# Row 0's side work on ScalarE, POOL and VectorE in another order, shared's first rounding behind silu, and the expert's number loaded without a bounds check

## The chip, the cores and the metric

One core of a Trainium2 chip runs the kernel. The metric is the device time of one execution in microseconds (us). Inside the core, TensorE multiplies matrices, VectorE, ScalarE and POOL (GpSimd) work on vectors, and SyncE (SP) issues most of the loads and all of the stores. Every engine runs its own instructions in the order in which they are written; semaphores tie the engines together.

## The reference

Eight rows, each with 256 positions of 128 channels, pass through two layers that pick their weights per row.

```python
# layer 0, the expert is the argmax of cond_8's row
expert = jnp.argmax(opcode_onehot, axis=-1)
up   = einsum('bsd,bhd->bsh', x, W_up[expert]) + b_up[expert]        # h = 256
gate = einsum('bsd,bhd->bsh', x, W_gate[expert]) + b_gate[expert]
x = x + einsum('bsh,bdh->bsd', silu(up) * gate, W_down[expert]) + b_down[expert]
# layer 1, the top two of eight experts by softmax(cond_8), weights normalised, and a shared one
mlp(x, g, u, d) = einsum('bsi,ih->bsh', gelu_tanh(x @ g) * (x @ u), d)   # i = 512
x = x + w0 * mlp(x, expert0) + w1 * mlp(x, expert1) + mlp(x, shared)
```

All of it is float32.

## The kernel before

**Split products.** A float32 operand is split into a rounded part (`hi`, type fp32r) and a rest (`lo`, value minus `hi`). A product is then three matmuls into one PSUM bank: hi*hi, lo*hi and hi*lo (lines 759, 760 and 763). Only layer 0 of rows 0 and 1 multiplies plain float32 (`up0_first`, `gate0_first_rows`, `down0_first`), because its weights have just arrived. So every weight that is used from then on needs a rounding on ScalarE (`round_...`, a CAST into `w_hi`) and a subtraction on POOL (`rest_...`, a TENSOR_TENSOR into `w_lo`). Weights go by pieces: `W0_PIECES` of layer 0 are gate and up (512 columns) and down (256); `W1_PIECES` of layer 1 are gate and up (1024 columns) and down (512). For row 0 the 1024 columns come in two halves (`round_w1_first` for the first expert, `round_w1_second` for the second one), and the shared weights in three parts (`round_shared(0)` to `round_shared(2)`).

**Rounds.** Layer 1 of a row is six rounds: shared, first expert and second expert, each in two halves of 256 hidden columns. Here they are numbered through, round n = 6 * row + step. In a round TensorE makes a gate bank and an up bank (`up1`, 12 matmuls), ScalarE takes gelu of the gate bank, VectorE multiplies it with the up bank (`product`, which also applies the mixing weight), ScalarE rounds the result (`round_h`), VectorE subtracts (`rest_h`), and TensorE multiplies with the down weights (`down1`, 6 matmuls). TensorE's order is written out in `layer1`: `up1` of round n+2, then `down1` of round n. After step 1 it does layer 0's up and gate of the row two ahead (`up0`, 12 matmuls), after step 5 that row's down (`down0`, 6 matmuls).

**Side work.** What belongs to the row two ahead, or to the next row's weights, is slotted between the rounds by a table of steps (`W0_AT`, `W1_AT`, `TANH_AT`, `SILU_AT` and others, lines 57 to 65). In row 0 much of it is exceptional (`first=True`), since the weights only arrive then.

**Start.** SyncE reads the expert's number out of `top_i` with `value_load(..., min_val=0, max_val=E - 1)` (line 273) before each load of expert weights. ScalarE runs exp, rounds the shared gate and up half (`round_shared(0)`), loads the table for silu, takes silu of row 0, loads the gelu table, and goes on to the roundings and to row 1's tanh (`half_tanh(1)`). On TensorE six constant matmuls (`keep_warm`) stand ahead of row 0's first matmul (line 782). VectorE's work after round 1's product includes `rest_x(2)` (line 689), a subtraction of two SBUF operands, x minus its rounded part, which `up0(2)` needs.

Of the kernel before, what the change touches and what calls it, by code (L numbers as in the profile page):

```python
# [70 lines left out]
def program(nc, x_t, cond, w0_packed, w1_packed, shared_packed, out_t):  # L71
    ctx = ExitStack()
    with ctx:
# [184 lines left out]
        @block.sync  # L258
        def _(sp):
            sp.dma_start(route_sb[:, :], cond.rearrange("(b e) -> b e", e=E)).then_inc(route_loaded, 16)  # L260

            def load_shared(n):
                lo, hi = SHARED_PIECES[n]
                sp.dma_start(w1_raw[0][0][:, lo:hi], shared_packed[:, lo:hi]).then_inc(shared_loaded[n], 16)

            def load_x(n):
                lo, hi = X_PIECES[n]
                sp.dma_start(x[:, lo * S:hi * S], x_piece(n)).then_inc(x_loaded[n], 16)

            def expert_of(b, k):  # L270

                sp.wait_ge(routed, 1)
                return sp.value_load(top_i[b:b + 1, k:k + 1], min_val=0, max_val=E - 1)  # L273

            def load0(b):

                if b >= W0_RING:
                    sp.wait_ge(x1_done, b - W0_RING + 1)
                sp.dma_start(raw0(b)[:, :], w0_of(expert_of(b, 0))).then_inc(w0_loaded[b % W0_RING], 16)

            def load0_first(expert):

                w = w0_of(expert)
                sp.dma_start(raw0(0)[:, 0:GATE0], w[:, 0:GATE0]).then_inc(w0_in_loaded, 16)
                sp.dma_start(raw0(0)[:, GATE0:W0], w[:, GATE0:W0]).then_inc(w0_loaded[0], 16)

            def load1(b, k):

                if b >= 2:
                    sp.wait_ge(w1_split[k][1], b - 1)  # L290
                expert = expert_of(b, k - 1)
                sp.dma_start(w1_raw[k][b % 2][:, :],
                             w1_packed[bass.ds(expert, 1), :, :].rearrange("e p n -> (e p) n")
                             ).then_inc(w1_loaded[k][b % 2], 16)
# [24 lines left out]
            load1(1, 2)  # L319
            for b in range(B):  # L320
                if b + 2 < B:
                    load1(b + 2, 1)
                if b:
                    store(b - 1)
                if b + 2 < B:
                    load1(b + 2, 2)
                if b + 2 + AHEAD < B:
                    load0(b + 2 + AHEAD)
            store(B - 1)
            sp.wait_ge(stored, 16 * B)  # L330
# [3 lines left out]
        def _(pool):  # L334
# [27 lines left out]
            def rest_w1_second(n):  # L362
                lo, hi = W1_FIRST[n]
                pool.wait_ge(w1_hi_second[n], 1)
                nc.gpsimd.tensor_tensor(w1_lo[2][:, lo:hi], w1_raw[2][0][:, lo:hi], w1_hi[2][:, lo:hi].bitcast(F32),
                                        ALU.subtract).then_inc(w1_second_split[n], 1)
# [24 lines left out]
                nc.gpsimd.tensor_tensor(row(x1_lo, b), row(x1, b), row(x1_hi, b).bitcast(F32),  # L391
                                        ALU.subtract).then_inc(x1_lo_done, 1)

            def layer1(b, odd, first=False, with0=True, last=False, residual=True):

                pieces = b * len(W1_AT) + len(W1_AT) - 2
                for s in range(STEPS):
                    if first and s == 1:
                        rest_w1_second(1)
                        rest_x1(1)  # L400
                        rest_w1(*W1_AT[0][:2], pieces, 0)
                    if s in W0_AT and with0 and not (first and s == 0):
                        rest_w0(b + AHEAD, W0_AT[s])
                    if s in W1_AT and not (first and s < 2):
                        k, n, ahead = W1_AT[s]
                        if not ahead or not last:
                            rest_w1(k, n, pieces + sorted(W1_AT).index(s), (odd + ahead) % 2)
                    if s == BIAS_AT and with0 and not first:
                        halve_bias(b + AHEAD)
                    if s == X_LO_AT and residual and not first:  # L410
                        rest_x1(b + 1)
                    if s == SIGMOID_AT and with0 and not first:
                        sigmoid(b + AHEAD)
                    if s == X_AT and b + AHEAD + 1 < B:
                        rest_x(b + AHEAD + 1)
# [9 lines left out]
            rest_w0(AHEAD, 0)  # L425
            rest_w1_second(0)
            rest_w1(1, 1, 1, 0)
            layer1(0, 0, first=True)
            for b in range(1, B):
                layer1(b, b % 2, with0=b + AHEAD < B, last=b == B - 1, residual=b < B - 1)  # L430

# [2 lines left out]
        def _(act):  # L434
# [86 lines left out]
            def layer1(b, odd, first=False, with0=True, last=False, residual=True):  # L521

                for s in range(STEPS):
                    if last and s == STEPS - 2:
                        round_h(b * STEPS + s, s)
                        gelu(b * STEPS + s + 1, s + 1, HALF)
                    elif last and s == STEPS - 1:
                        round_h(b * STEPS + s, s, HALF)
                    else:
                        gelu(b * STEPS + s + 1, (s + 1) % STEPS)  # L530
                        round_h(b * STEPS + s, s)
                    if first and s == 0:
                        round_w1_first(1)
                        round_x(AHEAD)
                    if s == ROUND_AT and with0:
                        round_h0(b + AHEAD)
                    if first and s == 1:
                        round_w0(AHEAD, 0)
                        round_w1_second(0)
                        round_w1(0, 0, 1, 1, first=True)  # L540
                    elif first and s == 2:
                        round_w1_second(1)
                        round_w1(0, 0, 2, 1, first=True)
                    elif s in W1_AT and not (first and s == 0):
                        k, n, ahead = W1_AT[s]
                        if not ahead or not last:
                            round_w1(b + ahead, (odd + ahead) % 2, k, n)
                    if s in W0_AT and with0 and not (first and s == 0):
                        round_w0(b + AHEAD, W0_AT[s])
                    if s == TANH_AT and with0:  # L550
                        half_tanh(b + AHEAD)
                    if s == X_HI_AT and residual:
                        round_x1(b + 1)
                    if s == X_AT and b + AHEAD + 1 < B:
                        round_x(b + AHEAD + 1)

            act.wait_ge(top_d_done, 1)
            nc.scalar.activation(top_e[:, :, :], top_d[:, :, :], ACT.Exp).then_inc(top_e_done, 1)
            round_shared(0)
            act.wait_ge(zeroed, 1)  # L560
            nc.scalar.activation(table_out[:, 0:1], table_in[:, :], ACT.Silu)
            silu(0)
            nc.scalar.activation(table_out[:, 1:2], table_in[:, :], ACT.Gelu_apprx_tanh)
            round_shared(1)
            half_tanh(1)
            round_w1_first(0)
            round_shared(2)
            gelu(0, 0)
            layer1(0, 0, first=True)
            for b in range(1, B):  # L570
                layer1(b, b % 2, with0=b + AHEAD < B, last=b == B - 1, residual=b < B - 1)
# [3 lines left out]
        def _(dve):  # L575
# [127 lines left out]
            def layer1(b, odd, first=False, residual=True, with0=True, last=False):  # L703

                for s in range(STEPS):
# [20 lines left out]
                            residual0(b + 1)  # L726
                    if first and s == TANH_AT:
                        sigmoid(AHEAD)
                        silu(AHEAD)
                    if with0:  # L730
                        if s == SILU_AT and not first:
                            silu(b + AHEAD)
                        if s == PRODUCT_AT:
                            product0(b + AHEAD)
                        if s == REST_AT:
                            rest_h0(b + AHEAD)
# [237 lines left out]
```

## Time and profile before

| | |
|---|---|
| runs | 127.74, 128.15 and 128.03 us, median 128.03 us |
| profiled execution | 128.52 us, of which the profile's span is 126.7 us |
| TensorE busy | 123.0 us of the span |
| ScalarE, VectorE, POOL busy | 100.7, 90.9 and 87.2 us |
| granted TensorE clock | 1.000 over the whole span |
| HBM traffic | 147 GB/s over the span |

The profile gives start and length of every instruction on each engine. A row of a timeline reads: start in us, length in us, engine, line, operation, what it writes and what it reads, count; in brackets the idle time before it and who ended it. PE is TensorE's matmul, PEld its weight load, SPq SyncE's queue. The 1.8 us between the span and the execution's own time lie around the kernel.

### The profile page before, as it was taken

The numbers are of one execution on the slowest core, as the hardware profiler recorded it, in microseconds if no ns is written. First come the engines' busy times: TensorE is split into PE (matmuls) and PEld (weight loads), VectorE is DVE, ScalarE is ACT, GpSimd is POOL, SyncE is SP. The second block draws the span as 40 slices with busy tenths as digits, with TensorE's granted clock in tenths as the row PEclk, the third lists the DMA queues.
The fourth block names the chain that finished last, engine by engine and source line by source line (L and its number), as shares of the span: only waits on it lengthen the run. The fifth ranks groups of instructions, "written<-read, shape, count | busy, mean of one in ns | idle before, by whom it ended". The sixth has DMA issues, their size and how long they took to land.

```text
span 126.7 us, 2835 instructions
## 1 busy us (share of the span) xinstructions
PE 123.0 (97%) x1008; PEld 117.6 (93%) x1008; DVE 90.9 (72%) x176; ACT 100.7 (79%) x188; POOL 87.2 (69%) x77
## 2 busy tenths in 40 slices
PE   7999999999999999999999999999999999999991
PEld 2369989899999999999999999999999999999991
DVE  1757784997739974698639975698639975758591
ACT  4687889998689877998779976998769965985660
POOL 0314689999978976698787986698766971597000
PEclk9999999999999999999999999999999999999999
DMA  2799997674396038800793029400790010001001
GB/s 43 248 298 344 412 419 311 240 248 142 89 319 258 3 56 307 305 0 0 213 326 130 0 33 328 184 0 0 189 319 35 5 44 2 0 0 44 3 0 41
DMA packets 5792, 18.82 MB, mean 148 GB/s; under 512 B 658, under 2 KB 1810, under 8 KB 5778
## 3 DMA queue, kind: packets, MB, share of 16 engines
q1 hardware_dynamic: 5632, 18.37, 42.6%
q10 hardware_dynamic: 146, 0.26, 0.5%
q8 instruction: 8, 0.13, 0.5%
q14 instruction: 6, 0.05, 0.1%
HBM read 17.58 MB, written 1.05 MB: 147 GB/s over the span
## 4 chain that ended last, share of the span: by engine, by line
PE 79%; DMA 5%; DVE 5%; ACT 3%; issue 3%; SPq 3%; DVEq 0%
PE up_ps L759 10%; PE up_ps L760 10%; PE up_ps L763 10%; PE gate_ps L759 8%; PE gate_ps L760 8%; PE gate_ps L763 8%; PE out_ps L759 8%; PE out_ps L763 8%; PE out_ps L760 8%; DMA w_raw<-shared 4%; DVE h_lo_apart L696 1%; DMA route_sb<-cond 1%; SPq L273 1%; ACT gelu_h L492 1%; DVE h_first L648 1%
## 5 line engine op out<-in xcount | busy, mean ns | idle before, releaser
L353 POOL TENSOR_TENSOR w_lo<-w_raw,w_hi 128x512 fp32r<-128x512 f32 (+1 forms) x30 | 54.0, 1818 | 10.6 <-ACT w_hi L463 10.5
L680 DVE SCALAR_TENSOR_TENSOR up_ps<-gelu_h,mix,up_ps 128x512 f32<-128x512 f32 x31 | 23.4, 754 | 23.2 <-PE up_ps L763 22.1
L492 ACT ACTIVATE gelu_h<-gate_ps 128x512 f32<-128x512 f32 (+1 forms) x49 | 28.8, 593 | 10.9 <-PE gate_ps L763 10.5
L759 PE MATMUL gate_ps<-x_hi,w_hi 128*128 128x256 f32 x107 | 29.8, 279 | 0.0
L760 PE MATMUL gate_ps<-x_hi,w_lo 128*128 128x256 f32 x107 | 29.6, 277 | 0.0
L763 PE MATMUL gate_ps<-x_lo,w_hi 128*128 128x256 f32 x107 | 29.6, 277 | 0.0
L763 PE MATMUL up_ps<-x_lo,w_hi 128*128 128x256 f32 x107 | 29.6, 277 | 0.0
L759 PE MATMUL up_ps<-x_hi,w_hi 128*128 128x256 f32 x107 | 29.6, 277 | 0.0
L760 PE MATMUL up_ps<-x_hi,w_lo 128*128 128x256 f32 x107 | 29.6, 277 | 0.0
L696 DVE TENSOR_TENSOR h_lo<-up_ps,h_hi 128x512 fp32r<-128x512 f32 x42 | 28.7, 684 | 0.1
L463 ACT CAST w_hi<-w_raw 128x512 fp32r<-128x512 f32 (+1 forms) x30 | 25.0, 834 | 1.9 <-PE out_ps L763 1.8
L499 ACT CAST h_hi<-up_ps 128x512 fp32r<-128x512 f32 x42 | 24.5, 584 | 0.6 <-DVE up_ps L680 0.4
L763 PE MATMUL out_ps<-h_lo,w_hi 128*128 128x256 f32 x86 | 24.0, 279 | 0.0
L759 PE MATMUL out_ps<-h_hi,w_hi 128*128 128x256 f32 x86 | 23.9, 278 | 0.0
L760 PE MATMUL out_ps<-h_hi,w_lo 128*128 128x256 f32 x86 | 23.8, 277 | 0.0
L759 PEld LDWEIGHTS gate_ps<-x_hi,w_hi 128*128 128x128 f32 x107 | 20.1, 188 | 0.3 <-POOL w_lo L359 0.2
L760 PEld LDWEIGHTS gate_ps<-x_hi,w_lo 128*128 128x128 f32 x107 | 20.2, 188 | 0.0
L760 PEld LDWEIGHTS up_ps<-x_hi,w_lo 128*128 128x128 f32 x107 | 20.2, 188 | 0.0
L763 PEld LDWEIGHTS up_ps<-x_lo,w_hi 128*128 128x128 f32 x107 | 20.1, 188 | 0.0
L763 PEld LDWEIGHTS gate_ps<-x_lo,w_hi 128*128 128x128 f32 x107 | 20.1, 188 | 0.0
L759 PEld LDWEIGHTS up_ps<-x_hi,w_hi 128*128 128x128 f32 x107 | 20.1, 188 | 0.0
L341 POOL TENSOR_TENSOR w_lo<-w_raw,w_hi 128x512 fp32r<-128x512 f32 (+1 forms) x12 | 12.1, 1010 | 6.6 <-ACT w_hi L454 6.6
(104 smaller groups left out, 204.8 us busy)
## 6 DMA issues: line engine op xcount, KB each, us to landing
w_raw<-w SPq DMA_DIRECT2D x15, 768.0 KB, 4.7
w_raw<-w SPq DMA_DIRECT2D x7, 386.5 KB, 4.5
out_t<-x SPq DMA_DIRECT2D x8, 128.0 KB, 4.6
w_raw<-shared SPq DMA_DIRECT2D x3, 256.0 KB, 4.0
w_raw<-w SPq DMA_DIRECT2D x2, 256.0 KB, 3.3
w_raw<-w SPq DMA_DIRECT2D x1, 512.0 KB, 6.2
x<-x_t SPq DMA_DIRECT2D x1, 512.0 KB, 7.9
x<-x_t ACTq DMA_DIRECT2D x1, 256.0 KB, 3.6
```

The source lines that it names most:

```text
L273: return sp.value_load(top_i[b:b + 1, k:k + 1], min_val=0, max_val=E - 1)
L341: nc.gpsimd.tensor_tensor(w0_lo[:, cols], raw0(b)[:, lo:hi], w0_hi[:, cols].bitcast(F32), ALU.subtract).then_inc(w0_lo_done, 1)
L353: nc.gpsimd.tensor_tensor(w1_lo[k][:, lo:hi], w1_raw[k][odd][:, lo:hi], w1_hi[k][:, lo:hi].bitcast(F32), ALU.subtract).then_inc(w1_split[k ...
L463: nc.scalar.copy(w1_hi[k][:, lo:hi], w1_raw[k][odd][:, lo:hi]).then_inc(w1_hi_done, 1)
L492: nc.scalar.activation(gelu_h[s % H_RING][:, cols], gate1_ps[s % GATE_RING][:, cols], ACT.Gelu_apprx_tanh).then_inc(gelu_done, 1)
L499: nc.scalar.copy(h_hi[slot(n)][:, cols], h_at(s, parts)[:, cols]).then_inc(h_hi_done, 1)
L648: nc.vector.scalar_tensor_tensor(chunk(h0_at(b), c), gate0_at(b, c), bias0(b, C0 + c), chunk(silu0[b == 1], c), ALU.add, ALU.mult).then_in ...
L680: ins = nc.vector.scalar_tensor_tensor(h_at(s, parts)[:, cols], gelu_h[r][:, cols], mix[:, bass.ds(b * TOP_K + k - 1, 1)], up, ALU.mult, A ...
L696: nc.vector.tensor_tensor(h_lo[r][:, cols], h_at(s, parts)[:, cols], h_hi[r][:, cols].bitcast(F32), ALU.subtract).then_inc(h_lo_done, 1)
L759: nc.tensor.matmul(out, w_hi, m_hi, start=start, stop=False)
L760: nc.tensor.matmul(out, w_lo, m_hi, start=False, stop=False)
L763: return nc.tensor.matmul(out, w_hi, m_lo, start=False, stop=stop)
```

## The change

SyncE loads the expert's number without a check at run time:

```diff
-                return sp.value_load(top_i[b:b + 1, k:k + 1], min_val=0, max_val=E - 1)
+                expert = sp.value_load(top_i[b:b + 1, k:k + 1])
+                return nc.s_assert_within(expert, 0, E - 1,
+                                          skip_runtime_bounds_check_because="max_index numbers the E places of a row")
```

ScalarE's start, and its side work of row 0, which a list of its own now sets step by step:

```diff
             nc.scalar.activation(top_e[:, :, :], top_d[:, :, :], ACT.Exp).then_inc(top_e_done, 1)
-            round_shared(0)
             act.wait_ge(zeroed, 1)
             nc.scalar.activation(table_out[:, 0:1], table_in[:, :], ACT.Silu)
             silu(0)
+            round_shared(0)
...
             round_w1_first(0)
+            gelu(0, 0)
             round_shared(2)
-            gelu(0, 0)
...
+                        if first and s == 0:
+                            round_w1_first(1)
                         round_h(b * STEPS + s, s)
-                    if first and s == 0:
-                        round_w1_first(1)
-                        round_x(AHEAD)
+                    if first:
+                        beside_first(s)
+                        continue
...
+            def beside_first(s):
+                if s == 0:
+                    round_x(AHEAD)
+                    round_w0(AHEAD, 0)
+                elif s == 1:
+                    round_w1_second(0)
+                    round_w1(0, 0, 1, 1, first=True)
+                    round_x1(1)
+                elif s == 2:
+                    round_w1_second(1)
+                    half_tanh(AHEAD)
+                elif s == 3:
+                    round_w1(0, 0, 2, 1, first=True)
+                    round_w0(AHEAD, 1)
+                elif s == 4:
+                    round_w1(1, 1, 1, 0)
+                else:
+                    round_h0(AHEAD)
+                    round_w1(1, 1, 2, 0)
+                    round_x(AHEAD + 1)
```

In row 1, step 0, ScalarE now takes `round_w0(3, 0)` and both down pieces of row 1 (`round_w1(1, 1, 1, 1)` and `round_w1(1, 1, 2, 1)`). POOL follows: `rest_x(3)` goes behind the two subtractions of 1024 columns, `rest_w1(1, 1, ...)` of row 1 to row 1's step 0. On VectorE, `silu(AHEAD)` of row 0 moves from step 2 to step 3:

```diff
                     if first and s == TANH_AT:
                         sigmoid(AHEAD)
-                        silu(AHEAD)
                     if with0:
-                        if s == SILU_AT and not first:
+                        if s == SILU_AT:
                             silu(b + AHEAD)
```

ScalarE at the start, from the exp to the second shared rounding; `table_out` is a dummy that brings a function table in. Before:

```order
L558 ACTIVATE top_e<-top_d 128x64
L519 CAST w1_hi0<-w1_raw0_0 128x512
L561 ACT_TABLE_LOAD
L561 ACTIVATE table_out<-table_in 128x1
L471 ACTIVATE silu0_0<-up0_ps,w0_raw0 128x256
```

and now:

```order
L585 ACTIVATE top_e<-top_d 128x64
L587 ACT_TABLE_LOAD
L587 ACTIVATE table_out<-table_in 128x1
L477 ACTIVATE silu0_0<-up0_ps,w0_raw0 128x256
L477 ACTIVATE silu0_0<-gate1_ps0,w0_raw0 128x256
L525 CAST w1_hi0<-w1_raw0_0 128x512
```

The rounding of the shared weights stands behind both silu instructions. ScalarE around rounds 0 to 2, from the first expert's first rounding on; `h1_hi_apart` is round 0's rounded product. Before:

```order
L508 CAST w1_hi1<-w1_raw1_0 128x512
L519 CAST w1_hi0<-w1_raw0_0 128x512
L492 ACTIVATE gelu_h1_0<-gate1_ps0 128x512
L492 ACTIVATE gelu_h1_1<-gate1_ps1 128x512
L499 CAST h1_hi_apart<-up1_ps0 128x512
L508 CAST w1_hi1<-w1_raw1_0 128x512
L442 CAST x_hi<-x 128x256
L492 ACTIVATE gelu_h1_2<-gate1_ps0 128x512
L499 CAST h1_hi1<-up1_ps1 128x512
L454 CAST w0_hi<-w0_raw2 128x512
```

and now:

```order
L514 CAST w1_hi1<-w1_raw1_0 128x512
L498 ACTIVATE gelu_h1_0<-gate1_ps0 128x512
L525 CAST w1_hi0<-w1_raw0_0 128x512
L498 ACTIVATE gelu_h1_1<-gate1_ps1 128x512
L514 CAST w1_hi1<-w1_raw1_0 128x512
L505 CAST h1_hi_apart<-up1_ps0 128x512
L448 CAST x_hi<-x 128x256
L460 CAST w0_hi<-w0_raw2 128x512
L498 ACTIVATE gelu_h1_2<-gate1_ps0 128x512
L505 CAST h1_hi1<-up1_ps1 128x512
```

Round 0's gelu stands ahead of the last shared rounding, the first expert's second rounding ahead of round 0's `round_h`, and row 2's `round_w0` ahead of round 2's gelu. VectorE around round 3, from row 2's sigmoid on. Before:

```order
L625 TENSOR_SCALAR sigmoid0<-tanh0 128x512
L633 SCALAR_TENSOR_TENSOR silu0_0<-up0_ps,w0_raw2,sigmoid0 128x256 x2
L696 TENSOR_TENSOR h1_lo_apart<-up1_ps0,h1_hi_apart 128x512
L680 SCALAR_TENSOR_TENSOR up1_ps1<-gelu_h1_1,mix,up1_ps1 128x512
L680 SCALAR_TENSOR_TENSOR up1_ps2<-gelu_h1_2,mix,up1_ps2 128x512
```

and now:

```order
L652 TENSOR_SCALAR sigmoid0<-tanh0 128x512
L723 TENSOR_TENSOR h1_lo_apart<-up1_ps0,h1_hi_apart 128x512
L707 SCALAR_TENSOR_TENSOR up1_ps1<-gelu_h1_1,mix,up1_ps1 128x512
L660 SCALAR_TENSOR_TENSOR silu0_0<-up0_ps,w0_raw2,sigmoid0 128x256 x2
L707 SCALAR_TENSOR_TENSOR up1_ps2<-gelu_h1_2,mix,up1_ps2 128x512
```

Silu stands behind round 3's `rest_h` and round 4's product. On TensorE no instruction moves. On SyncE the pair of instructions behind each of the 23 loads of `top_i` is gone.

## Rows read from the trace of the kernel before

**Rows 1.** The page, busy us by engine (share of the span) and instructions
```profile
PE 123.0 (97%) x1008; PEld 117.6 (93%) x1008; DVE 90.9 (72%) x176; ACT 100.7 (79%) x188; POOL 87.2 (69%) x77
```

**Rows 2.** The chain that ended last, 3.0 to 3.9 us: start, us, what
```profile
3.07 0.18 SPq L273
...
3.52 0.35 SPq L284
```

**Rows 3.** Line 284 alone, row 0's first weights: issue to landing
```profile
DMA to landing us min/median/max: 2.2/2.2/2.2
```

**Rows 4.** TensorE's weight loads in order of time, row 0's first
```profile
5.88 0.30 PEld L782 LDWEIGHTS up_ps<-x,w_raw 128*128 128x128 f32 x2 [0.87 <-issue]
```

**Rows 5.** ScalarE in order of time, the first silu
```profile
6.68 0.47 ACT L471 ACTIVATE silu<-up_ps,w_raw 128x256 f32<-128x256 f32 x1
```

**Rows 6.** TensorE's weight loads in order of time, two with idle time before them
```profile
16.63 0.19 PEld L759 LDWEIGHTS gate_ps<-x_hi,w_hi 128*128 128x128 f32 x1 [0.22 <-POOL w_lo L359]
...
24.18 0.19 PEld L759 LDWEIGHTS out_ps<-h_hi_apart,w_hi 128*128 128x128 f32 x1 [0.34 <-DVE h_lo_apart L696]
```

**Rows 7.** TensorE's matmuls in order of time, at the places where starts lie apart
```profile
16.34 0.28 PE L763 MATMUL out_ps<-h_lo_apart,w_hi 128*128 128x256 f32 x1
16.63 0.39 PE L759 MATMUL gate_ps<-x_hi,w_hi 128*128 128x256 f32 x1
...
18.17 0.38 PE L759 MATMUL out_ps<-h_hi,w_hi 128*128 128x256 f32 x1
...
23.76 0.28 PE L763 MATMUL up_ps<-x_lo,w_hi 128*128 128x256 f32 x1
24.18 0.39 PE L759 MATMUL out_ps<-h_hi_apart,w_hi 128*128 128x256 f32 x1
```

**Rows 8.** TensorE's matmuls, last ones of the gate banks of rounds 0 and 1
```profile
11.60 0.28 PE L763 MATMUL gate_ps<-x_lo,w_hi 128*128 128x256 f32 x1
...
12.73 0.28 PE L763 MATMUL gate_ps<-x_lo,w_hi 128*128 128x256 f32 x1
```

**Rows 9.** ScalarE in order of time, 12.6 to 15.5 us
```profile
12.68 1.08 ACT L492 ACTIVATE gelu_h<-gate_ps 128x512 f32<-128x512 f32 x2
14.11 0.59 ACT L499 CAST h_hi_apart<-up_ps 128x512 fp32r<-128x512 f32 x1 [0.34 <-DVE up_ps L684]
14.59 0.62 ACT L508 CAST w_hi<-w_raw 128x512 fp32r<-128x512 f32 x1
15.11 0.40 ACT L442 CAST x_hi<-x 128x256 fp32r<-128x256 f32 x1
```

**Rows 10.** POOL in order of time, 5 to 17 us
```profile
5.29 1.26 POOL L347 TENSOR_TENSOR w_lo<-w_raw,w_hi 128x512 fp32r<-128x512 f32 x1 [4.86 <-ACT w_hi L519]
8.85 0.22 POOL L378 TENSOR_SCALAR half_bup<-w_raw 128x2 f32<-128x2 f32 x1 [2.29 <-DMA w_raw<-w]
...
15.29 1.28 POOL L359 TENSOR_TENSOR w_lo<-w_raw,w_hi 128x512 fp32r<-128x512 f32 x1 [0.96 <-ACT w_hi L508]
16.54 0.39 POOL L378 TENSOR_SCALAR half_bup<-w_raw 128x2 f32<-128x2 f32 x1
```

**Rows 11.** VectorE in order of time, 5.6 to 16.9 us
```profile
5.69 0.90 DVE L617 TENSOR_TENSOR rw_n<-rw,row_b 128x16 f32<-128x16 f32 x1
...
14.77 0.68 DVE L696 TENSOR_TENSOR h_lo_apart<-up_ps,h_hi_apart 128x512 fp32r<-128x512 f32 x1
15.37 0.68 DVE L684 TENSOR_TENSOR up_ps<-gelu_h,up_ps 128x512 f32<-128x512 f32 x1
15.96 0.89 DVE L689 TENSOR_TENSOR x_lo<-x,x_hi 128x256 fp32r<-128x256 f32 x1
```

**Rows 12.** TensorE's busy time and matmuls (x) in two stretches
```profile
25.00:44.00 19.00, 19.00 (x164) 1.00 0.53 179
46.00:65.00 19.00, 19.00 (x170) 1.00 0.55 170
```

**Rows 13.** ScalarE in order of time, round 8's gelu
```profile
30.83 0.60 ACT L492 ACTIVATE gelu_h<-gate_ps 128x512 f32<-128x512 f32 x1 [0.27 <-PE gate_ps L763]
```

More of the change, by code:

```diff
@@ L392, in rest_x1, with layer1 @@
                                         ALU.subtract).then_inc(x1_lo_done, 1)
-            def layer1(b, odd, first=False, with0=True, last=False, residual=True):
+            def layer1(b, odd, with0=True, last=False, residual=True):
                 pieces = b * len(W1_AT) + len(W1_AT) - 2
                 for s in range(STEPS):
[L398 to L402, printed above, removed]
+                    if s in W0_AT and with0:
                         rest_w0(b + AHEAD, W0_AT[s])
-                    if s in W1_AT and not (first and s < 2):
+                    if b == 1 and s == 0:
+                        rest_w1(*W1_AT[STEPS - 1][:2], pieces - 1, 1)
+                    if s in W1_AT:
                         k, n, ahead = W1_AT[s]
@@ L407, in layer1 @@
                             rest_w1(k, n, pieces + sorted(W1_AT).index(s), (odd + ahead) % 2)
-                    if s == BIAS_AT and with0 and not first:
+                    if s == BIAS_AT and with0:
                         halve_bias(b + AHEAD)
-                    if s == X_LO_AT and residual and not first:
+                    if s == X_LO_AT and residual:
                         rest_x1(b + 1)
-                    if s == SIGMOID_AT and with0 and not first:
+                    if s == SIGMOID_AT and with0:
                         sigmoid(b + AHEAD)
@@ L427, in _ @@
             rest_w1(1, 1, 1, 0)
-            layer1(0, 0, first=True)
+            rest_w1_second(1)
+            rest_x1(1)
+            rest_w1(2, 1, 2, 0)
+            rest_w0(AHEAD, 1)
+            rest_w1(1, 0, 3, 1)
+            rest_w1(2, 0, 4, 1)
+            rest_x(AHEAD + 1)
             for b in range(1, B):
@@ L530, in layer1 @@
                         gelu(b * STEPS + s + 1, (s + 1) % STEPS)
+                        if first and s == 0:
+                            round_w1_first(1)
                         round_h(b * STEPS + s, s)
-                    if first and s == 0:
-                        round_w1_first(1)
-                        round_x(AHEAD)
+                    if first:
+                        beside_first(s)
+                        continue
                     if s == ROUND_AT and with0:
                         round_h0(b + AHEAD)
[L537 to L544, printed above, removed]
+                    if s in W0_AT and with0 and b == 1:
+                        round_w0(b + AHEAD, W0_AT[s])
+                    if b == 1 and s == 0:
+                        round_w1(1, 1, *W1_AT[STEPS - 1][:2])
+                    if s in W1_AT:
                         k, n, ahead = W1_AT[s]
@@ L547, in layer1 @@
                             round_w1(b + ahead, (odd + ahead) % 2, k, n)
-                    if s in W0_AT and with0 and not (first and s == 0):
+                    if s in W0_AT and with0 and b > 1:
                         round_w0(b + AHEAD, W0_AT[s])
```

## The prediction

> **What bounds the kernel now.** I read the page first, then the chain of waits, then each engine in order of time over the first 32 us. TensorE is busy for 123.0 of 126.7 us [rows 1]. From row 0's first matmul at about 5.9 us to the end it is one long queue, so only two things can change the time: when its work begins, and the holes in it. The holes all lie in row 0. One at 16.63 waits for POOL's `rest_w1_first(1)`, one at 24.18 for VectorE's `rest_h` of round 3 [rows 6], and a smaller one at 18.17 waits for `rest_h` of round 1 [rows 7]. A matmul behind a hole also lasts 0.38 or 0.39 us instead of 0.28, and its follower starts that much later, so a hole costs its width plus 0.11 us. At 16.63: 16.63 - 16.34 = 0.29 between starts where 0.11 is usual, so 0.18 + 0.11 = 0.29 us. At 24.18: 0.42 - 0.11 + 0.11 = 0.42 us. At 18.17 the start is some 0.06 late, so 0.17 us. Together 0.88 us: this and the start are what the change can reach.
>
> **The check.** Behind the first load of `top_i` stand two instructions that go. The longer one takes 0.18 us [rows 2]; with the short one and the gaps around both it is 0.29 us. The first weights are issued 0.29 us earlier, row 1's (two checks) some 0.55, later ones more. The first weights land at 3.52 + 2.2 = 5.72 [rows 2, 3], and TensorE's load starts at 5.88, which the trace puts down to its own issue and not to the DMA [rows 4]. If the six constant matmuls ahead held it, the earlier landing gives nothing; if the landing did, at most 0.2 us, as those matmuls still have to drain. I take 0.1. The other 22 checks hide: SyncE then waits for POOL or sits far ahead of use.
>
> **Silu first.** A rounding of this size takes 0.62 us [rows 9] and stood ahead of silu's table load, so ScalarE is ready at about 6.06 instead of 6.68 [rows 5]. But silu also needs TensorE's banks, and the first is done some 0.7 us behind the matmul that follows the load at 5.88 [rows 4], that is, just before 6.68; the second bank follows some 0.4 later, as silu's second half does. Hence 0 to 0.1 us beside the DMA's gain; I take 0.05. The shared rounding then ends near 8.0 and POOL's subtraction (1.3 us) near 9.4, more than a microsecond ahead of round 0 at 10.6: hidden. Start together: g = 0.15 us, range 0 to 0.3.
>
> **The hole at 16.63.** Now gelu of round 0 starts at its bank, 11.60 + 0.28 + 0.04 = 11.92 - g [rows 8], the shared rounding 0.49 behind it (two gelus in 1.08 us [rows 9]) and ends at 13.03, gelu of round 1 starts at 12.73 + 0.32 = 13.05, `round_w1_first(1)` at 13.54, `round_h` at 14.06 (a spacing of 0.52, [rows 9]), `round_x(2)` at 14.54, `round_w0(2, 0)` at 14.85, ending 15.47, all minus g. POOL: `rest_shared(2)` at 13.11, `rest_w1_first(1)` at 14.36 (spacing 1.25, as from 15.29 to 16.54 [rows 10]), ending 15.65. TensorE wants it at 16.4. The hole goes: -0.29.
>
> **What comes in its place.** POOL then runs `halve_bias` at 15.61, a matter of 0.22 us when nothing disturbs it [rows 10], and `rest_w0(2, 0)` at about 15.78, 1.29 us long. In the kernel before, the latter's rounding stood behind the gelu of round 2, and POOL came to it only after `rest_x(2)` was over. VectorE: `rest_h` of round 0 is free at 14.72, product of round 1 at 15.32, and `rest_x(2)` starts at 15.91 (spacings 0.60 and 0.59 [rows 11]). So an operation with two SBUF inputs starts 0.13 us after a long POOL subtraction. The trace shows twice what that means. An operation on 16 columns at 5.69 takes 0.90 us and ends at 6.59, right behind POOL's subtraction of 5.29 to 6.55; and `rest_x(2)` at 15.96 takes 0.89 and ends 0.28 behind the POOL instruction that ends at 16.57 [rows 10, 11]. So it waits for POOL's end: now 17.07 + 0.28 = 17.35, 1.44 us after its start. Behind it on VectorE stand product and `rest_h` of round 1; before, they brought TensorE from 16.85 to 18.17, 1.32 us, so `down1` of round 1 starts at 17.35 + 1.32 = 18.67 - g, where it could have started at about 17.75 - g and did start at 18.17 [rows 7]. This gives +0.50 - g against before, the hole at 16.63 already counted.
> The Trainium skill, page "SBUF — State Buffer", section "Who interferes with whom", has the rule behind it: VectorE with two SBUF inputs and a GpSimd instruction that reads SBUF want one shared pair, whoever comes first holds it for the whole instruction, and the other stands still. Both rows agree with it. By it the sum is as here; were it only a slowdown as long as the old row (0.89 us), `down1` would come 0.55 earlier and the kernel would take about 127.4 us.
>
> **The hole at 24.18.** Silu (0.88 us) leaves the place ahead of round 3's `rest_h`. That operation then waits only for ScalarE, whose gelu of round 4 and `round_h` follow TensorE's gate bank directly: it ends some 0.75 us ahead of need. -0.42. Silu now delays the product of round 5, and `rest_h` of rounds 4 and 5 comes out within 0.05 us of need: 0 to 0.25 us, I take 0.1.
>
> **Sum.** +0.50 - 0.15 - 0.42 + 0.1 = +0.03, within its own accuracy nothing; small holes of the same stretch that I do not list (0.1) go with the rest: -0.08. On the profiled execution 128.52 becomes 128.44; that execution is 0.5 above the median, as one run may be, so I carry the difference to the median: 128.03 - 0.08 = 127.95 us.
>
> **Rivals.** (1) *VectorE gets in first.* The 0.13 us is a difference of two chains of five latencies each. If `rest_x(2)` starts before POOL's subtraction, it takes half a microsecond, `down1` of round 1 is on time, and the holes go for good: -0.88 - 0.15 + 0.1, near -0.93: 127.1 us. For it: if row 2's weights land later than I think, POOL starts later. Against it: loads are issued 0.8 us earlier and ScalarE reaches this rounding at 14.85.
> (2) *ScalarE late in row 1, slower.* In step 0 of row 1 three roundings of 0.52 us each stand ahead of round 8's gelu. Before, gelu came there 0.27 us before its bank was ready [rows 13]; I reckon it now comes about 0.7 us after, of which 0.45 is covered by the slack of round 7's `rest_h`. It decides if gelu of round 8 starts over 0.45 us behind its bank: then up to 0.3 + 0.11 us. With the collision, g = 0 and 0.1 for the tight places: 127.95 + 0.15 + 0.4 = 128.5 us.
> (3) *TensorE's pace changes.* Between 25 and 44 us it starts 164 matmuls where later stretches of the same length have 170 [rows 12], at the same granted clock, without holes; this costs some 0.7 us and I know no cause. If the change removes the stretch, 127.3 us; if it lengthens it, 128.4.
> (4) *No effect at the start:* the check and the table load both hide, g = 0: 128.1 us, inside the forecast.
>
> **How the numbers follow.** The forecast with (4): 0.51. Rival (1): 0.30. Rival (2): 0.11. Rival (3): 0.08, mostly on the fast side. The range must reach to 126.9 for (1) with g = 0.3, and to 128.4 to take in part of (2): 126.9 to 128.4. The likeliest case alone is 127.7 to 128.25. A measurement of this kernel tells 0.3% (0.38 us) from no change: faster than 127.65 is rival (1) and part of (3), 0.37; same 0.50; slower than 128.41 0.13.
>
> **What would show it.** Right: `rest_x(2)` on VectorE lasts over 1.2 us and ends just behind a POOL subtraction of layer 0's weights; TensorE's hole before `down1` of round 1 is 0.8 us or more; none before rounds 3's `down1` and `up1`. Rival (1): `rest_x(2)` under 0.6 us and no hole there. Rival (2): a hole before `down1` of round 7 near 32 us. The start: the first silu at 6.4 to 6.65. Wrong altogether: a hole that waits for a DMA in row 0, since then earlier issue has brought the loads in each other's way.

## The result, and the profile after

The changed kernel takes 128.88 us in the median of 15 runs (128.42 to 130.66), where the kernel before took 128.03 (127.46 to 128.71) beside it. The ratio is 1.005, with a 95% interval of 1.0028 to 1.0072: slower, by 0.4 to 0.9 us. A second timing of the same kernel, `again` below, gave 129.0 against 128.09, ratio 1.0066 [1.004, 1.0093]. The forecast was 127.95, and its range ended at 128.4.

The execution that was profiled with the result ran 1.8 us over the median (130.66 us; its first plain matmuls ran at half pace and layer 1 began at 12.86 us), so the rows of the changed kernel are taken from the profile of `again`: 128.98 us, of which 127.1 are the span. The page's busy times answer to [rows 1]:

```profile
PE 122.8 (97%) x1008; PEld 117.6 (93%) x1008; DVE 90.8 (71%) x176; ACT 100.4 (79%) x188; POOL 87.2 (69%) x77
```

Nobody works more or less than before. The difference lies in where TensorE stands still. POOL, VectorE and then TensorE's weight loads, each in order of time, at the place where [rows 10, 11 and 6] were read:

```profile
13.34 1.30 POOL L349 TENSOR_TENSOR w_lo<-w_raw,w_hi 128x512 fp32r<-128x512 f32 x1
14.59 1.29 POOL L361 TENSOR_TENSOR w_lo<-w_raw,w_hi 128x512 fp32r<-128x512 f32 x1
15.84 0.22 POOL L380 TENSOR_SCALAR half_bup<-w_raw 128x2 f32<-128x2 f32 x1
16.02 1.29 POOL L343 TENSOR_TENSOR w_lo<-w_raw,w_hi 128x512 fp32r<-128x512 f32 x1
...
14.91 0.69 DVE L723 TENSOR_TENSOR h_lo_apart<-up_ps,h_hi_apart 128x512 fp32r<-128x512 f32 x1 [0.57 <-ACT h_hi_apart L505]
15.52 0.69 DVE L711 TENSOR_TENSOR up_ps<-gelu_h,up_ps 128x512 f32<-128x512 f32 x1
16.11 1.48 DVE L716 TENSOR_TENSOR x_lo<-x,x_hi 128x256 fp32r<-128x256 f32 x1
17.52 0.74 DVE L707 SCALAR_TENSOR_TENSOR up_ps<-gelu_h,mix,up_ps 128x512 f32<-128x512 f32 x1
18.18 0.68 DVE L723 TENSOR_TENSOR h_lo<-up_ps,h_hi 128x512 fp32r<-128x512 f32 x1
...
18.91 0.19 PEld L785 LDWEIGHTS out_ps<-h_hi,w_hi 128*128 128x128 f32 x1 [0.87 <-DVE h_lo L723]
```

POOL begins `rest_w0(2, 0)` (line 343) at 16.02, VectorE `rest_x(2)` (line 716) 0.09 us later. POOL ends at 17.31, `rest_x(2)` at 17.59, and round 1's product and `rest_h` come behind it. TensorE stands for 0.87 us ahead of round 1's down. That is the collision that the prediction described, at its place. Idle time shows nowhere else ahead of a layer 1 weight load of row 0; the waits of [rows 6] at 16.63 and 24.18 are gone. Some smaller gaps show only in the spacing of the matmuls:

```profile
17.96 0.28 PE L789 MATMUL up_ps<-x_lo,w_hi 128*128 128x256 f32 x1
18.91 0.39 PE L785 MATMUL out_ps<-h_hi,w_hi 128*128 128x256 f32 x1 [0.67 <-DVE h_lo L723]
19.13 0.28 PE L786 MATMUL out_ps<-h_hi,w_lo 128*128 128x256 f32 x1
...
26.43 0.28 PE L789 MATMUL up_ps<-x_lo,w_hi 128*128 128x256 f32 x1
26.66 0.36 PE L785 MATMUL out_ps<-h_hi,w_hi 128*128 128x256 f32 x1
...
33.56 0.28 PE L789 MATMUL up_ps<-x_lo,w_hi 128*128 128x256 f32 x1
33.72 0.39 PE L785 MATMUL out_ps<-h_hi,w_hi 128*128 128x256 f32 x1
```

A gap is counted here as in the prediction: the distance of the starts less the usual 0.113 us, plus the same for the start behind it. At 18.91 it is 0.84 + 0.11 = 0.95 us, at 26.66 it is 0.20 (down of round 4), at 33.72 some 0.16 (down of round 7), and one of 0.05 lies at 31.52 (down of round 6). Together 1.34 us. The kernel before, counted in the same way in the trace of the prediction, loses 1.01.

### The profile page after: what moved, and what is told of

Same layout as the page of the kernel before. It is cut to its first block, busy times and chain, and to the rows that moved or that the text cites. A ratio compares the mean times of both kernels' runs of the same rounds, so it can differ in the third digit from the quotient of the medians.

```text
span 128.9 us, 2790 instructions
## 1 busy us (share of the span) xinstructions
PE 124.3 (96%) x1008; PEld 118.4 (92%) x1008; DVE 90.8 (70%) x176; ACT 100.4 (78%) x188; POOL 87.2 (68%) x77
## 4 chain that ended last, share of the span: by engine, by line
PE 89%; DMA 3%; DVE 2%; issue 2%; ACT 1%; SPq 0%
PE up_ps L786 10%; PE up_ps L789 10%; PE up_ps L785 10%; PE gate_ps L786 9%; PE gate_ps L789 9%; PE gate_ps L785 9%; PE out_ps L785 9%; PE out_ps L789 9%; PE out_ps L786 8%; DMA w_raw<-w 2%; PE up_ps L808 2%; PE gate_ps L819 1%; DMA route_sb<-cond 1%; PE out_ps L830 1%; PE up_ps L819 1%
## 5 line engine op out<-in xcount | busy, mean ns | idle before, releaser
L355 POOL TENSOR_TENSOR w_lo<-w_raw,w_hi 128x512 fp32r<-128x512 f32 (+1 forms) x30 | 54.0, 1819 | 11.0 <-ACT w_hi L469 10.9
L785 PEld LDWEIGHTS out_ps<-h_hi,w_hi 128*128 128x128 f32 x86 | 16.1, 188 | 1.1 <-DVE h_lo L723 0.9
## 6 DMA issues: line engine op xcount, KB each, us to landing
out_t<-x SPq DMA_DIRECT2D x8, 128.0 KB, 4.8
```

The lines of the kernel that those rows point to most:

```text
L355: nc.gpsimd.tensor_tensor(w1_lo[k][:, lo:hi], w1_raw[k][odd][:, lo:hi], w1_hi[k][:, lo:hi].bitcast(F32), ALU.subtract).then_inc(w1_split[k ...
L785: nc.tensor.matmul(out, w_hi, m_hi, start=start, stop=False)
```

## The experiments

Each timed kernel ran beside the kernel before (whose medians there were 128.09, 127.95 and 128.1 us); ratios are its time over that of the kernel before. The table counts the gaps of every profiled execution as above, over layer 1's first 49 us, to a few hundredths; T0 is the start of layer 1's first matmul, and "down 1" the start of round 1's down, counted from T0. It is worked out from the rows of matmuls in order of time.

| kernel | median us | ratio, 95% interval | T0 | down 1 | gaps, us | the largest of them |
|---|---|---|---|---|---|---|
| before (prediction's trace) | 128.03 | 1 | 10.60 | 7.57 | 1.01 | 0.29 at 16.63, 0.42 at 24.18 |
| before2, before3 | 127.85, 127.65 (one execution each) | | 10.80, 10.63 | 7.23, 7.24 | 0.65, 0.61 | 0.42 at 24.04, 0.43 at 23.82 |
| nocheck | 128.32 | 0.9993 [0.9961, 1.0024] | 11.05 | 7.37 | 0.40 | 0.34 at 24.09 |
| silufirst | 128.0 | 0.9987 [0.9953, 1.0022] | 10.94 | 7.23 | 0.47 | 0.41 at 23.91 |
| silumove | 128.94 | 1.0079 [1.0051, 1.0107] | 11.28 | 7.23 | 1.06 | 0.39 at 24.22, 0.68 at 27.02 |
| again, after3 (the change) | 129.0, 128.95 (one execution) | 1.0066 [1.004, 1.0093] | 10.84, 11.11 | 8.06, 8.09 | 1.34, 1.04 | 0.95 at 18.91, 0.81 at 19.20 |
| order | 129.01 | 1.0061 [1.0033, 1.009] | 11.28 | 8.08 | 1.40 | 0.96 at 19.35 |
| siluback | 129.03 | 1.0077 [1.0049, 1.0105] | 10.57 | 8.07 | 1.40 | 0.96 at 18.64, 0.23 at 33.55 |
| w0back | 128.52 | 1.0045 [1.0024, 1.0066] | 11.11 | 7.38 | 0.61 | 0.54 at 23.05 |
| poolx | 127.85 | 1.0003 [0.9977, 1.0028] | 10.74 | 7.38 | 0.29 | 0.20 at 25.76 |
| poolx_silu | 128.49 | 1.0026 [0.9997, 1.0055] | 13.02 | 7.24 | 0.75 | 0.32 at 32.98 |

Behind the first 400 matmuls from T0 on, all 14 profiles (the one that came with the result included) take 68.35 to 68.38 us to the end of the span. So everything in which executions differ lies before that: T0, the gaps, and the spacing of the other matmuls (these 400 take 46.13 to 46.87 us without their gaps). A single profile fixes none of the three for its kernel. `w0back` shows it: its gaps are those of the kernel before, but its ratio is 1.0045.

### The change again, with a second profile

The changed kernel with no edit.

> The changed kernel itself, once more, for a trace of an execution that did not run over by two microseconds. Theory A (the start): the first weights are issued at 3.24 but land after 5.9 us again, TensorE's first matmul starts after 6.1, and the time is 0.5 to 1 us above before, near 128.8. Theory B (the row-0 order alone): the first matmul starts at 5.9 or earlier, and the loss sits in the hole of 0.7 to 0.9 us ahead of round 1's down, near 20 us.

129.0 us against 128.09. The loss is real, and its largest gap has the place and the releaser that the forecast named (18.91 us, of theory B). The first matmul starts at 5.96, not after 6.1 as theory A had it. But the forecast had +0.03 for start and holes together.

### The three parts apart

`nocheck` is the kernel before with line 273 alone changed:

```diff
-                return sp.value_load(top_i[b:b + 1, k:k + 1], min_val=0, max_val=E - 1)
+                expert = sp.value_load(top_i[b:b + 1, k:k + 1])
+                return nc.s_assert_within(expert, 0, E - 1,
+                                          skip_runtime_bounds_check_because="max_index numbers the E places of a row")
```

> Only the bounds check is gone. Theory A (earlier issue brings the loads in each other's way, and the first weights do not land earlier): 128.3 to 129.0 us, row 0's first matmul not before 5.9, now and then an execution 2 us longer in which the first 20 plain matmuls run at half pace. Theory B: 127.8 to 128.0 us, the check costs nothing and its absence gains up to 0.1.

`silufirst` is the kernel before with the shared rounding behind silu:

```diff
-            round_shared(0)
             act.wait_ge(zeroed, 1)
             nc.scalar.activation(table_out[:, 0:1], table_in[:, :], ACT.Silu)
             silu(0)
+            round_shared(0)
```

> Only the first shared rounding goes behind silu. Both theories: 127.9 to 128.05 us, since silu waits for TensorE's banks; first silu at 6.6, VectorE's 16-column operation near 5.7 back at 0.17 us.

`order` is the changed kernel with these two undone, so that only the order of the side work differs from before.

> Only row 0's and row 1's side work in the new order; check and start as before. Theory A: 127.9 to 128.1 us, what the collision of rest_x(2) with POOL costs is what the two old holes gave. Theory B: 128.5 to 129.0 us, the whole loss. In both rest_x(2) lasts 1.2 to 1.5 us.

The first two do nothing that can be measured (0.9993 and 0.9987), the order carries the whole loss (1.0061 against 1.0066 for everything). `nocheck`'s median stands at theory A's 128.3, but its ratio shows no loss. `silufirst` came out as expected: 128.0 us, first silu at 6.66, and VectorE's operation on 16 columns takes 0.17 us instead of the 0.90 of [rows 11]. In `nocheck`, row 0's first weights are issued at 3.2 instead of 3.5 us, and TensorE's first load comes at 6.03, not earlier than the 5.88 of [rows 4]. A wait for another load appears behind it. TensorE's weight loads of `nocheck` in order of time:

```profile
6.03 0.30 PEld L784 LDWEIGHTS up_ps<-x,w_raw 128*128 128x128 f32 x2 [1.01 <-issue]
...
9.40 0.73 PEld L784 LDWEIGHTS up_ps<-x,w_raw 128*128 128x128 f32 x4 [0.43 <-DMA w_raw<-w]
```

Such a wait does not come from the check's absence: `silufirst`, which has the check, shows one too (0.36 us at 9.30), and `before2`, with no edit at all, one at 6.93:

```profile
6.93 0.30 PEld L793 LDWEIGHTS gate_ps<-x,w_raw 128*128 128x128 f32 x2 [0.34 <-DMA w_raw<-w]
```

Over all profiles, TensorE's first load of the plain weights starts between 5.84 and 6.56. In the six with the check it is always 5.85 to 5.90. In the eight without it, it is 5.84 to 5.93 four times, 6.03 in `nocheck`, and 6.39 to 6.56 three times: `after3` waits until 6.39 for weights that it issued 0.3 us early. The earlier issue brought TensorE's start forward in none of them. Late starts are seen only without the check, which fits theory A, but so few profiles do not show that its absence brings them, and no loss can be measured in `nocheck`.

### The collision taken away

In `poolx` (from the changed kernel) POOL itself does `rest_x(2)`, just ahead of the subtraction that blocked VectorE:

```diff
             halve_bias(AHEAD)
+            pool.wait_ge(x_hi_done, 1)
+            nc.gpsimd.tensor_tensor(row(x_lo, AHEAD), row(x, AHEAD), row(x_hi, AHEAD).bitcast(F32),
+                                    ALU.subtract).then_inc(x_first_lo, 1)
             rest_w0(AHEAD, 0)
...
-                    if first and s == 0:
-                        rest_x(AHEAD)
```

> The changed kernel, but rest_x(2) stands on POOL, between halve_bias(2) and rest_w0(2, 0), instead of on VectorE. Theory C (the wait of rest_x(2) for POOL's subtraction is the loss): the hole of 0.85 us ahead of round 1's down goes, 128.1 to 128.3 us. Theory D (the loss is ScalarE's and VectorE's new order further on, the holes near 26.5 and 33.7 us): still 128.7 us or more, with those holes as wide or wider.

It takes 127.85 us, the same as before (1.0003) and 0.8 us under the changed kernel by the two ratios; theory C had 128.1 to 128.3. POOL, then VectorE of `poolx`, in order of time:

```profile
15.93 0.75 POOL L426 TENSOR_TENSOR x_lo<-x,x_hi 128x256 fp32r<-128x256 f32 x1
16.63 1.29 POOL L343 TENSOR_TENSOR w_lo<-w_raw,w_hi 128x512 fp32r<-128x512 f32 x1
...
15.48 0.69 DVE L714 TENSOR_TENSOR up_ps<-gelu_h,up_ps 128x512 f32<-128x512 f32 x1
16.26 0.76 DVE L710 SCALAR_TENSOR_TENSOR up_ps<-gelu_h,mix,up_ps 128x512 f32<-128x512 f32 x1
16.93 0.68 DVE L726 TENSOR_TENSOR h_lo<-up_ps,h_hi 128x512 fp32r<-128x512 f32 x1
```

Round 1's product starts at 16.26 instead of 17.52, and TensorE has no gap ahead of round 1's down, which comes 7.38 us behind T0 instead of 8.06. One operation moved to another engine gives back the whole loss: the collision is its cause. It also shows the limit of the change: with the collision gone nothing is gained against the kernel before that the timing can tell.

`w0back` keeps `rest_x(2)` on VectorE and lets POOL's subtraction come later, since ScalarE's rounding for it goes back by one step:

```diff
                 if s == 0:
                     round_x(AHEAD)
-                    round_w0(AHEAD, 0)
                 elif s == 1:
+                    round_w0(AHEAD, 0)
                     round_w1_second(0)
```

> The changed kernel, but ScalarE rounds row 2's first layer-0 piece only behind round 1's round_h, as before, so POOL's subtraction of it starts about 1.2 us later. Theory C: rest_x(2) finds POOL free, lasts 0.45 to 0.6 us, no hole ahead of round 1's down, 128.1 to 128.4 us. Theory D: 128.7 us or more whatever rest_x(2) does.

VectorE, POOL and TensorE's weight loads of `w0back`:

```profile
16.44 0.42 DVE L716 TENSOR_TENSOR x_lo<-x,x_hi 128x256 fp32r<-128x256 f32 x1
...
16.12 0.22 POOL L380 TENSOR_SCALAR half_bup<-w_raw 128x2 f32<-128x2 f32 x1
17.76 1.29 POOL L343 TENSOR_TENSOR w_lo<-w_raw,w_hi 128x512 fp32r<-128x512 f32 x1 [1.42 <-ACT w_hi L460]
...
23.05 0.19 PEld L785 LDWEIGHTS gate_ps<-x_hi,w_hi 128*128 128x128 f32 x1 [0.46 <-POOL w_lo L367]
```

Undisturbed, the same `rest_x(2)` takes 0.42 us, and the gap ahead of round 1's down is gone. But POOL stands for 1.42 us and is late by that for everything behind: a new gap of 0.54 us lies at 23.05, where TensorE waits for a rest of row 0's second expert. This order trades the collision for an idle POOL. Its time (128.52 us, ratio 1.0045) lies between, 0.1 above what theory C had and below theory D. But the gaps of this profile are in sum no more than those of the kernel before. It is longer by a later T0 and a wider spacing, which traces of other kernels have as well, so where the 0.6 us of the ratio lie is not shown.

### Silu alone

`silumove` is the kernel before with VectorE's `silu(2)` a step later, and nothing else:

```diff
                     if first and s == TANH_AT:
                         sigmoid(AHEAD)
-                        silu(AHEAD)
                     if with0:
-                        if s == SILU_AT and not first:
+                        if s == SILU_AT:
```

> The kernel before with one edit: VectorE takes silu(2) a step later, behind round 4's product. Both theories: the hole of 0.34 to 0.42 us ahead of round 3's down goes and one of 0 to 0.25 us comes near 26.5 us: 127.75 to 128.0 us.

Missed: 128.94 us, as slow as the whole change. ScalarE, VectorE, weight loads, then matmuls of `silumove`:

```profile
21.63 0.48 ACT L479 ACTIVATE tanh<-up_ps,half_bup 128x256 f32<-128x256 f32 x1
21.98 0.42 ACT L442 CAST x_hi<-x 128x256 fp32r<-128x256 f32 x1
22.28 0.62 ACT L492 ACTIVATE gelu_h<-gate_ps 128x512 f32<-128x512 f32 x1
22.77 0.60 ACT L499 CAST h_hi_apart<-up_ps 128x512 fp32r<-128x512 f32 x1
...
23.48 0.69 DVE L696 TENSOR_TENSOR h_lo_apart<-up_ps,h_hi_apart 128x512 fp32r<-128x512 f32 x1 [0.77 <-ACT h_hi_apart L499]
24.08 0.75 DVE L680 SCALAR_TENSOR_TENSOR up_ps<-gelu_h,mix,up_ps 128x512 f32<-128x512 f32 x1
24.74 0.87 DVE L633 SCALAR_TENSOR_TENSOR silu<-up_ps,w_raw,sigmoid 128x256 f32<-128x256 f32 x2
...
24.22 0.19 PEld L758 LDWEIGHTS out_ps<-h_hi_apart,w_hi 128*128 128x128 f32 x1 [0.30 <-DVE h_lo_apart L696]
26.98 0.19 PEld L758 LDWEIGHTS out_ps<-h_hi,w_hi 128*128 128x128 f32 x1 [0.60 <-issue]
...
26.31 0.28 PE L762 MATMUL up_ps<-x_lo,w_hi 128*128 128x256 f32 x1
27.02 0.36 PE L758 MATMUL out_ps<-h_hi,w_hi 128*128 128x256 f32 x1 [0.43 <-DVE h_lo L696]
```

Silu has left the place ahead of round 3's `rest_h`. VectorE now stands idle there for 0.77 us, and `rest_h` still comes no earlier, because ScalarE's `round_h` is only over at 23.37: the tanh and the rounding of x stand ahead of the gelu before it. So the gap at 24.22 stays. And behind silu, product and `rest_h` come too late for round 4's down: 0.68 us more. In all this profile has some 0.4 us more gaps than the kernel before; the ratio says 1.0 us, and where the rest lies is not shown.

`siluback` asks the opposite question: the changed kernel with `silu(AHEAD)` right behind `sigmoid(AHEAD)` again (the diff above, reversed).

> The changed kernel with one part undone: VectorE takes silu(2) right behind the sigmoid again. If the late silu costs here too (it delays round 5's product), the hole of 0.2 us near 26.5 us goes and none comes ahead of round 3's down, since ScalarE's new order has round 3's round_h ready early: 128.7 us, 0.2 below the changed kernel. If silu hid nothing there, 129.0 us or more with a hole ahead of round 3's down. The hole of 0.85 us ahead of round 1's down stays in both.

Missed by 0.3 us: 129.03. That is the time of the second branch, but the hole ahead of round 3's down that belonged to it is absent. The gap of 0.20 at round 4 goes, and the two small ones of `again` behind it are wider: 0.15 ahead of round 6's down and 0.23 ahead of round 7's. Matmuls of `siluback`, its ScalarE and its VectorE, around the second:

```profile
33.32 0.28 PE L790 MATMUL up_ps<-x_lo,w_hi 128*128 128x256 f32 x1
33.55 0.38 PE L786 MATMUL out_ps<-h_hi,w_hi 128*128 128x256 f32 x1
...
29.84 0.67 ACT L460 CAST w_hi<-w_raw 128x512 fp32r<-128x512 f32 x1
30.36 1.18 ACT L469 CAST w_hi<-w_raw 128x512 fp32r<-128x512 f32 x2
31.41 0.64 ACT L498 ACTIVATE gelu_h<-gate_ps 128x512 f32<-128x512 f32 x1
...
32.15 0.76 DVE L707 SCALAR_TENSOR_TENSOR up_ps<-gelu_h,mix,up_ps 128x512 f32<-128x512 f32 x1 [0.52 <-ACT gelu_h L498]
32.81 0.68 DVE L723 TENSOR_TENSOR h_lo<-up_ps,h_hi 128x512 fp32r<-128x512 f32 x1
```

Three roundings run into each other, and round 8's gelu starts behind them with no idle time ahead of it, where in [rows 13] it waited 0.27 us for TensorE. VectorE's product of round 8 waits for this gelu, and round 7's `rest_h` stands behind it. This is the place and the mechanism of rival (2), and `again` has it too: its gelu starts at 31.60 with no idle time ahead of it, and its gap is 0.16. Round 3 has no gap in `siluback` although silu is back. VectorE there: `rest_h` of round 3 ends at 24.07, TensorE's down comes at 24.39, and 0.96 us of that delay are the gap at round 1. One hole had paid for another.

`poolx_silu` takes that payment away: silu in its old place, and no collision.

> The changed kernel with rest_x(2) on POOL and silu(2) right behind the sigmoid again: both holes should go, which leaves some 0.1 us of them in the first 60 us against 0.65 in the kernel before: 127.5 us, ratio 0.996. If the sigmoid's wait for POOL (1.25 us in the version with rest_x(2) on POOL) pushes silu and with it round 3's rest_h past its need, a hole of 0.2 to 0.4 us stands near 23.5 us and the time is 127.8 us.

Missed: 128.49 us instead of 127.5 to 127.8. Its profiled execution began layer 1 some 2 us late, so only the places are read from it: gaps of 0.22 us at round 3's down, 0.32 ahead of round 6's and 0.23 ahead of round 7's. Without the collision, silu in its old place has its gap again; that this costs time is not shown, as the difference to `poolx` (1.0026 against 1.0003) is within both intervals.

### The kernels of the comparison, traced again

`before2` and `before3` are the kernel before, `after3` the changed one, unedited.

> The kernel before, once more, for a second trace of it. If the holes at 16.6 and 18.2 us are a feature of this kernel they stand there again (0.29 and 0.17 us lost); if they belong to an execution whose layer 1 starts early (10.60 us), they are gone when it starts at 10.8 us or later.

> The kernel before, a third trace: the hole ahead of round 3's down (0.42 us with its restart) again, the one that waits for rest_w1_first(1) only if round 0 starts before 10.7 us.

> The changed kernel, another trace: the hole of 0.95 us ahead of round 1's down, 0.2 us near 26.5 and 0.15 near 33.7, wherever round 0 starts, since VectorE's and POOL's chains both start from TensorE's banks.

They show what a single trace can't. A matmul of `before2` at the place of [rows 7]'s 18.17, then TensorE's weight loads with idle time of `before3`, then of `after3`, over row 0:

```profile
18.03 0.37 PE L759 MATMUL out_ps<-h_hi,w_hi 128*128 128x256 f32 x1
```

```profile
23.82 0.19 PEld L759 LDWEIGHTS out_ps<-h_hi_apart,w_hi 128*128 128x128 f32 x1 [0.36 <-DVE h_lo_apart L696]
```

```profile
19.20 0.19 PEld L785 LDWEIGHTS out_ps<-h_hi,w_hi 128*128 128x128 f32 x1 [0.73 <-DVE h_lo L723]
```

The gap of [rows 7] at 24.18 is in every trace with the old order. The one at 16.63, that waits for POOL's `rest_w1_first(1)`, is in none but the prediction's: it is absent from `before2`, `before3`, `nocheck` and `silufirst`. An early T0 does not bring it by itself, since `before3` starts layer 1 at 10.63, 0.03 us behind the prediction's trace. The one at 18.17, 0.17 us there, is 0.09 in `before2` and 0.05 in `before3`, and in the other two there is none of that size. `after3` has the gaps of 0.81 and 0.20 us ahead of the downs of rounds 1 and 4, but not the 0.15 near 33.7 that was expected.

## Why the prediction was wrong

**Bound by TensorE's queue: right in the main.** Its start, its gaps and its spacing make up what differs between the profiles. But gaps are not the only thing that moves: T0 differs by up to 0.7 us (the two profiles that began layer 1 some 2 us late left out) and the time of 400 matmuls without gaps by up to 0.74 us.

**The check and silu first: the hiding right, the gain not seen.** g was taken as 0.15 us, between 0 and 0.3. `nocheck` and `silufirst` measure no effect, though their intervals (-0.6 to +0.3 us) would not exclude one of that size. The first silu starts at 6.64 to 7.19 us in the profiles of kernels with the change's start (7.75 and more in the two whose layer 1 began 2 us late), against 6.68 in [rows 5] and a forecast of 6.4 to 6.65. What holds the start is not settled: the row of the first weight load names its issue throughout, that of the first matmul names the DMA in `nocheck`, `poolx` and `siluback` (0.26 to 0.28 us), `before3` (0.47) and `after3` (1.27). g = 0 is rival (4).

**The hole at 16.63 goes: right on the trace, of little worth.** It goes, but of five traces with the old order only this one has it.

**The collision: right, to some 0.1 us.** Forecast were 1.44 us for `rest_x(2)`, 0.13 us between the two starts and a down 0.92 us late. Measured in `again` are 1.48, 0.09 and 0.84, with the restart a gap of 0.95; over the traces the gap is 0.81 to 0.96. The order of the starts, on which rival (1) hung, came out as forecast in every trace of this order (`again`, `after3`, `order`, `siluback` and the result's own: 1.44 to 1.49 us for `rest_x(2)`, 0.08 to 0.14 us between the starts). That rival (1) did not come true hung on this tenth of a microsecond. The Trainium skill ("SBUF — State Buffer", "Who interferes with whom") calls the shared port pair an exclusive lock that blocks the latecomer for the whole instruction of the other. The traces agree: 0.42 us alone in `w0back`, 1.48 behind POOL, with its end 0.28 behind POOL's.

**The hole at 24.18 goes: right.** Round 3's `rest_h` ends 0.66 us ahead of need in `again` (at 23.81, down at 24.47) and 0.65 in `poolx` (22.91, down at 23.56); forecast was 0.75. `silumove` (0.39 us of gap left) and `poolx_silu` (0.22) add that this takes both moves: silu's, and ScalarE's tanh and rounding of x out of the way of round 4's gelu.

**The step that failed is "+0.50 - g against before, the hole at 16.63 already counted".** What the collision costs was known to a tenth; what it replaces was not. The prediction set 0.29 and 0.17 us of old gaps against it, from one trace, as if every execution paid them. In `before2` and `before3` the same two places cost 0.09 and 0.05. Against them the collision (0.92 us on the mean of four traces) costs 0.92 - 0.07 = 0.85 us, not 0.46 to 0.50. The column "down 1" of the table says it in one number: round 1's down starts 8.06 to 8.09 us behind T0 with the collision. Against the 7.57 of the prediction's trace that is the forecast +0.50; against the 7.23 to 7.37 of the other old-order traces it is +0.7 to +0.86. The argument that this trace's difference could be carried to the median passed over the same point: that execution was 0.5 us above the median, and some 0.4 of it were such gaps (1.01 against 0.65 and 0.61). Its 400 matmuls also took 0.6 us more between the gaps than those of `before2` and `before3` (46.78 against 46.16 and 46.13), which no change of the side work could give or take.

**A second term was too small:** 0.1 us for the tight places. Measured are 0.20 at round 4's down in `again`, and 0.21 in all (0.05 and 0.16) ahead of the downs of rounds 6 and 7, the latter being rival (2)'s place near 32 us: about 0.4 in `again` and `order`, 0.2 in `after3`. So rival (2) came true in part beside the forecast mechanism, not in place of it. (The forecast's last subtraction, +0.03 - 0.1, is -0.07 and not -0.08; that changes nothing.)

**The sum with these terms.** Collision +0.85, round 3 -0.42, small old gaps near 22 us -0.14 (in the three traces of before, not in `nocheck` and `silufirst`), tight places +0.2 to +0.4, start 0: +0.5 to +0.7. Counted directly, the five traces with the old order and silu in place (the three of before, `nocheck`, `silufirst`) lose 0.63 us on the mean, the four of the new one (`again`, `after3`, `order` and the result's own with 1.44) 1.31: +0.7. The ratios of the change's two timings, 1.005 and 1.0066, are +0.64 and +0.85 us.

**Rival (1)** (VectorE first, 127.1) fell in every trace. Its better cousin `poolx` shows that its time was too hopeful as well: with no collision at all the kernel is at 127.85, since the 0.88 us it would have won are 0.4 to 0.65 in the four other old-order traces. **Rival (3)**, another pace of TensorE, is no effect of the change: without their gaps the first 400 matmuls from T0 on take 46.13 to 46.87 us in the five old-order traces (mean 46.53) and 46.24 to 46.65 in the four of the new one (mean 46.44). Matmuls in two stretches, of `again`, against [rows 12]:

```profile
25.00:44.00 19.00, 19.00 (x162) 1.00 0.52 175
46.00:65.00 19.00, 19.00 (x170) 1.00 0.52 166
```

and of `before2`:

```profile
25.00:44.00 19.00, 19.00 (x170) 1.00 0.53 179
46.00:65.00 19.00, 19.00 (x170) 1.00 0.54 183
```

The kernel before alone has 164 or 170 matmuls in the first stretch.

What stays open: why the gap at 16.63 came in one execution and no other, where `w0back` and `silumove` lose the 0.6 us each that their gaps do not account for, whether late landings come from the earlier issue, and whether an order exists that beats both kernels. None of those run does.

## What to carry to other kernels

A hole in a critical queue is worth what it costs in most executions, so where a forecast rests on holes of a few tenths, read them in two or three traces of the same kernel before crediting their removal. Moving work earlier on one engine lets a second engine start earlier, and here that put POOL's 1.3 us subtraction 0.1 us ahead of VectorE's 0.4 us one: check every such pair of starts, and if they are close, give both operations to one engine, which here gave the loss back and no more. Holes are not independent: one early hole hides those behind it, so removing them one by one shows costs that the first trace didn't.

## What the runs showed of the hardware

- VectorE's subtraction of 128x256 from two SBUF operands takes 0.42 us alone (`w0back`) and 1.44 to 1.49 behind a POOL subtraction that started 0.08 to 0.14 us before it; it ends 0.28 us after POOL's. No idle time shows: the wait is inside the length of its row. The same subtraction takes 0.75 us on POOL itself.
- Two SBUF inputs are not needed for such a wait. The sigmoid's last step, a TENSOR_SCALAR of 128x512 with one SBUF input, takes 0.55 to 1.31 us in 13 traces, and in each it ends 0.28 or 0.29 us behind a POOL subtraction that started before it. POOL and VectorE of `poolx`:

```profile
20.38 1.30 POOL L367 TENSOR_TENSOR w_lo<-w_raw,w_hi 128x512 fp32r<-128x512 f32 x1
...
20.71 1.25 DVE L655 TENSOR_SCALAR sigmoid<-tanh 128x512 f32<-128x512 f32 x1 [0.32 <-ACT tanh L488]
```

- At a granted clock of 1.00 the starts of matmuls stand 0.113 us apart over most of the span, and some 0.118 in parts of the stretch from 25 to 44 us: 162 matmuls in `again` (some four of the eight missing lie in its counted gaps), 163 in `nocheck`, 164 in the first trace of before, 170 in the second and 169 in the third. The kernel does not decide it, and the cause is open.
- Row 0's first two plain matmuls take 0.67 us in eight of the profiles and 0.86 to 1.19 in the other six (`again`, `order`, `w0back`, `silumove`, `poolx_silu` and the result's own), at a granted clock of 1.00 in the rows of `again` and `order`. Two matmuls of `order`, in order of time:

```profile
5.90 1.19 PE L806 MATMUL up_ps<-x,w_raw 128*128 128x256 f32 x2
6.89 0.79 PE L806 MATMUL gate_ps<-x,w_raw 128*128 128x256 f32 x2
```

  In `order` and `silumove` that moves the first silu from 6.7 to 7.20 us and T0 with it (11.28), more than the check and silu's move together were forecast to give.
